# Gate products and ranks moved to a bank of the scores, and a new order of the main loop

## Chip, core and metric

One Trainium2 chip, one of its cores. The metric is the device time in microseconds (us) from one launch of the kernel, the median of several runs. TensorE does the matmuls, VectorE, ScalarE and GpSimd (POOL) the rest, SyncE (SP) starts most transfers. Each engine works through its own queue in order and waits on semaphores for the others.

## What is computed

64 sequences of 128 tokens, 64 features. A token stage (embedding, weighted neighbours, a small network with layer norm and SiLU), attention with eight heads of 32 under a mask that lets a query see the odd keys before it and its own, and a mixture of 16 experts of which each token takes two. The reference, cut:

```python
weighted = where(adj & ~eye, rel_dist, 0)
x = concatenate([atom_embed[ids], einsum('bij,bjd->bid', weighted, neighbor_embed[ids]) * w_rd])
h = silu(layernorm(x @ w1 + b1) * gamma + beta) @ w2 + b2
h = h + attention(_layernorm(h))      # allowed = (j < i) & (j % 2 == 1) | (i == j)
logits = einsum('bsd,de->bse', _layernorm(h), gate_w) + gate_b
top_probs, top_idx = top_k(softmax(logits), 2)          # normalised to sum 1
hidden = silu(einsum('bsd,edh->bseh', y, w1)) * einsum('bsd,edh->bseh', y, w2)
h = h + einsum('bseo,bse->bso', einsum('bseh,eho->bseo', hidden, w3), dispatch)
```

## The kernel before

The kernel has two parts. In the first, a loop runs over 16 groups g of four sequences (NG = 16, GB = 4). Its bodies for groups 0 and 1 are written out, those of 2 to 13 are a hardware loop (Fori) on TensorE and ScalarE, and 14 and 15 are written out again, 15 in an order of its own; VectorE's and GpSimd's hardware loops have slightly other limits. At a loop's end each engine jumps back. The second part takes the tokens sorted by expert, 128 at a time, through the experts; the change leaves it alone.

No scheduler is at work: on each engine body(g) lists steps by hand, and several groups overlap in it. The steps, by name:

- Token stage of g + 1 or g + 2: on GpSimd mask_cast, mask_product and mask_own make the weights (tile weighted) and one_hots the one-hot ids; on TensorE tok_weighted transposes the weights into ps_g0, tok_embed and tok_neighbors accumulate in ps_tok, tok_z transposes the normalised rows into ps_g0, h_bias and tok_w2 give the stage's result in ps_tok. ScalarE evicts (tok_wt, tok_nbr), squares (tok_squares, tile sq_a), takes rstd as Ln and Exp (rs_a), and makes the sigmoid from an Exp, a Ln and an Exp (tok_exp, tok_sigmoid, tile en); VectorE sums (tok_stats), scales (tok_norm, tile z_tok) and multiplies (tok_silu, tok_gated).
- h_squares, h_stats, rstd (rs_b), y_norm: the layer norm ahead of the attention, tile y_tok. turn_y transposes it into ps_g1; high_parts and whole_y evict, split_y subtracts; keys (ps_g0 and ps_g1, tile g_sb), even_qk (k_even), products (qk_prod) and values (v_odd, v_even) follow.
- Attention of g in two passes p of two sequences: scores into the two banks of ps_scores, row_maxima, diagonal, own_max (tile row_max), softmax (VectorE subtracts, ScalarE takes the exp, tile probs), turn_probs (probs_t), attend and own_key into ps_z, denominators, normalize (zn), turn_z (zt), project_out, add_attention (resid).
- Gate of g - 1: gate_squares, rstd (rs_c), gate_norm (y2), on TensorE gate_y (two transposes) and gate (two small matmuls), on VectorE gate_logits, gate_first and gate_second (maximum, compare, first index, one-hot, each waiting for the one before; tiles lg, mx, eq, rk, oh), picked_sums, on TensorE rank, then slot_base, slots, weigh_picks. GpSimd's fill copies the rows, route adds the picks up for the next rank, and send writes the rows to their slots in DRAM with eight indirect transfers.

The first part uses eight banks of PSUM: ps_tok, ps_pt, ps_g0, ps_g1, two of ps_scores and two of ps_z. The gate's transposes and logits (gate_bank, line 286) share ps_g1 with turn_y, keys and values, and the ranks share ps_g0 with keys and tok_weighted. So turn_y waits for the first pick step of group g - 2 (line 743), and keys for its slot_ready (line 754). SP loads the pairs of group g once the product of g - 1 is done, and the ids once one_hots of g - 1 is.

## Time and profile before

| | us |
|---|---|
| median of 3 runs (678.03 to 678.68) | 678.57 |
| the profiled execution | 679.21 |
| its span, first to last instruction | 677.4 |
| TensorE busy in it | 571.1 (84%) |
| VectorE busy | 411.4 (61%) |
| ScalarE busy | 353.9 (52%) |
| GpSimd busy | 377.7 (56%) |

The main loop runs from about 38 to 433 us of the span, the sorting of the last group and the first reloads until about 460, the experts until the end. Busy time alone does not tell a limit: matmuls are pipelined, so the starts of TensorE's instructions are read rather than their ends, and a wait is read as the idle time in brackets at the end of a row, with what ended it.

### The profile page before, as it was taken

How to read it: one execution, taken by the hardware profiler on the slowest of the kernel's cores; microseconds unless marked ns; L12 is line 12 of the kernel's file. 1: busy time of each engine (PE TensorE's matmuls, PEld its weight loads, DVE VectorE, ACT ScalarE, POOL GpSimd, SP SyncE). 2: the span in 40 equal slices, each digit the busy share in tenths (PEclk: the TensorE clock that was granted, in tenths of full speed). 3: DMA queues.
4: the chain of work that ended last, by engine and by line, in shares of the span. 5: the costliest groups of instructions: out<-in, count | busy, mean ns of one | idle time of the engine just before them, and what ended most of it. 6: DMA issues, size and time to landing. Idle time of an engine off the chain costs nothing.

```text
span 677.4 us, 15578 instructions
## 1 busy us (share of the span) xinstructions
PE 571.1 (84%) x3943; PEld 443.8 (66%) x3944; DVE 411.4 (61%) x1133; ACT 353.9 (52%) x851; POOL 377.7 (56%) x484
## 2 busy tenths in 40 slices
PE   3879999999999999999999998887987888889700
PEld 2557877777777777777777776535666676668500
DVE  4665887877877887787787787623433334333205
ACT  1346876786686686686676685303433334332300
POOL 6621244744744754654664545451777777777750
PEclk9969999999999999999999999997999979795955
DMA  3940110210210210220120000022252222220028
GB/s 76 188 77 1 32 47 11 56 45 10 55 47 8 55 49 7 55 51 13 46 59 12 16 25 23 21 54 46 59 178 60 58 60 57 57 49 28 26 74 317
DMA packets 74755, 37.43 MB, mean 55 GB/s; under 512 B 54054, under 2 KB 66726, under 8 KB 74598
## 3 DMA queue, kind: packets, MB, share of 16 engines
q1 hardware_dynamic: 63382, 25.44, 16.8%
q0 software_dynamic: 8704, 9.06, 4.1%
q10 hardware_dynamic: 2640, 2.58, 1.2%
q8 instruction: 14, 0.23, 0.1%
q14 instruction: 15, 0.12, 0.1%
HBM read 22.73 MB, written 14.32 MB: 55 GB/s over the span
## 4 chain that ended last, share of the span: by engine, by line
PE 64%; DVE 16%; issue 9%; ACT 5%; DMA 3%; POOL 2%; DVEq 1%; SPq 0%; ACTq 0%; POOLq 0%
PE bank L647 22%; PE ps_z L647 17%; PE ps_scores L647 10%; PE bank L828 3%; PE bank L1090 3%; PE bank L1062 3%; PE bank L863 2%; PE bank L718 2%; ACT probs_t L1274 2%; DMA ew_high<-expert_out 1%; ACT g_sb L1242 1%; POOL expert_out L637 1%; PE bank L695 1%; DVE parts_t L1625 1%; DVE lg L1757 1%
## 5 line engine op out<-in xcount | busy, mean ns | idle before, releaser
L637 POOL DMA_INDIRECT expert_out<-y_rows,ends x144 | 139.8, 971 | 61.8 <-issue 40.4
L593 POOL DMA_INDIRECT sorted_rows<-rows,slot_u x120 | 120.2, 1002 | 47.5 <-issue 38.1
L457 POOL TENSOR_TENSOR weighted<-rel_sb,adj_f 128x512 f32<-128x512 f32 x16 | 24.1, 1506 | 90.9 <-PE bank L695 90.7
L647 PE MATMUL ps_z<-v_odd,probs_t 128*128 128x66 f32 x496 | 60.8, 275 | 0.0
L647 PEld LDWEIGHTS ps_z<-v_odd,probs_t 128*128 128x128 f32 x496 | 58.7, 191 | 0.6
L1274 ACT ACTIVATE probs_t<-bank 128x512 f32<-128x512 f32 x64 | 38.1, 597 | 30.2 <-PE bank L828 28.1
L1436 ACT ACTIVATE x_t<-bank 128x512 fp32r<-128x512 f32 x36 | 21.5, 597 | 59.3 <-PE bank L1062 59.3
L1257 ACT ACTIVATE v_odd<-bank 64x128 f32<-64x128 f32 x128 | 35.2, 275 | 26.3 <-PE bank L647 25.1
L647 PE MATMUL bank<-ew_sb,probs 128*128 x288 | 45.4, 307 | 1.3 <-ACT probs L1442 0.9
L1653 DVE TENSOR_REDUCE row_max<-ps_scores 128x16 f32<-128x1024 f32 x32 | 39.0, 1218 | 12.0 <-PE ps_scores L647 12.0
L1957 DVE TENSOR_TENSOR g_sb<-probs_t,ps_scores 128x512 f32<-128x512 f32 x18 | 12.4, 688 | 54.9 <-ACT probs_t L1449 54.9
L647 PEld LDWEIGHTS bank<-ew_sb,probs 128*128 128x128 f32 x288 | 40.7, 217 | 5.4 <-issue 2.8
L472 POOL TENSOR_SCALAR one_hot<-ids_sb,atom_no 100x512 bf16<-100x512 int32 x16 | 26.4, 1650 | 31.7 <-PE bank L647 21.3
L1957 DVE TENSOR_TENSOR g_sb<-probs_t,ps_z 128x512 f32<-128x512 f32 x18 | 12.4, 688 | 49.5 <-ACT probs_t L1449 49.5
L647 PE MATMUL ps_scores<-ew_high,x_t 128*128 x72 | 29.2, 405 | 14.5 <-issue 8.9
L1669 DVE TENSOR_TENSOR probs<-ps_scores,row_max 128x1024 f32<-128x1024 f32 x32 | 38.9, 1215 | 2.8 <-DVE row_max L1661 2.7
L828 PE MATMUL bank<-ident,probs 128*128 128x128 f32 x256 | 39.8, 278 | 0.6 <-ACT probs_t L1274 0.5
L647 PE MATMUL ps_z<-wo_sb,zt 128*128 128x128 f32 x248 | 37.8, 288 | 0.0
L647 PE MATMUL ps_scores<-g_sb,y_t 64*128 64x256 f32 x256 | 37.6, 413 | 0.0
L1242 ACT ACTIVATE g_sb<-bank 128x512 f32<-128x512 f32 x32 | 17.4, 595 | 36.4 <-PE bank L647 36.4
L1265 ACT ACTIVATE probs<-probs 128x1024 f32<-128x1024 f32 x32 | 33.8, 1057 | 4.1 <-DVE probs L1669 3.7
L828 PEld LDWEIGHTS bank<-ident,probs 128*128 128x128 f32 x256 | 29.0, 142 | 10.2 <-issue 7.0
(274 smaller groups left out, 1497.8 us busy)
## 6 DMA issues: line engine op xcount, KB each, us to landing
pads<-sorted_rows SPq DMA_DIRECT2D x142, 33.0 KB
rel_sb<-_fside_BSS_rel_dist_dram SPq DMA_DIRECT2D x32, 128.0 KB
ids_sb<-in_x_dram SPq DMA_DIRECT2D x16, 200.0 KB
expert_out<-y_rows,ends POOLq DMA_INDIRECT x144, 2.2
ew<-in_L_ffn_w_dram SPq DMA_DIRECT2D x4, 512.0 KB, 9.9
out_dram<-resid SPq DMA_DIRECT2D x32, 64.0 KB
resid<-out_dram ACTq DMA_DIRECT2D x1, 2048.0 KB
sorted_rows<-rows,slot_u POOLq DMA_INDIRECT x120
```

What stands on the lines that cost most here:

```text
L472: pool.tensor_scalar(one_hot[:].rearrange("p b (two t) -> p b two t", two=2), ids_sb[:].rearrange("p b (t two) -> p b two t", two=2), atom ...
L593: pool.indirect_dma_start(sorted_rows, bass.IndirectOffsetOnAxis(ap=at[:, k, b:b + 1], axis=0), src[:, k, b, :], None).then_inc(rows_sent, 16)
L637: pool.indirect_dma_start(expert_out, bass.IndirectOffsetOnAxis(ap=ends[:, q, u, 1:2].bitcast(U32), axis=0), y_rows[:, q, u, :], None).the ...
L647: return pe.matmul(out, lhsT, rhs, start=start, stop=stop, skip_group_check=True)
L828: last = pe.transpose(bank[:, j * P:(j + 1) * P], probs[:, p, c, at:at + P], ident[:])
L1242: act.activation(g_sb[:, 2 * i:2 * i + 2, :, :].rearrange("p r b k -> p (r b k)"), ps_g[i][:], ACT.Copy).then_inc(g_ready[i], 1)
L1257: act.activation(v_odd[i * HALF:(i + 1) * HALF, b, :, i, 0:DH], odd[:, :, i, :], ACT.Copy)
L1265: act.activation(q, q, ACT.Exp).then_inc(p_ready[p], 1)
L1274: act.activation(probs_t[:, b % 2, :, :].rearrange("p j t -> p (j t)"), probs_bank(g, b)[:], ACT.Copy)\
L1653: dve.tensor_reduce(row_max[:, p, :], s, AXX, ALU.max).then_inc(max_step[p], 1)
L1669: dve.tensor_tensor(probs[:, p, :, :].rearrange("p c (h k) -> p (c h) k", h=H), s, bc(row_max[:, p, :], HALF), ALU.subtract).then_inc(sub_ ...
L1957: dve.tensor_tensor(hidden[:, q % 2, :, :], silu[:, q % 2, :, :], h2, ALU.mult).then_inc(hid_ready[q % 2], 1)
```

## The change

The gate's transposes, logits and ranks of groups 0 to 13 go to the first bank of ps_scores, between the use of scores(g, 1) and the next scores(g + 1, 0); the waits go with them. On all engines the body is in another order: turn_z(g, 1), values(g, 3) and tok_z of the next group move across the body's boundary, keys and even_qk are split up, tok_weighted goes from the middle of a body to the end of the one before. The prologue and group 15's body follow. Counts and shapes of the instructions stay.

The diff, cut to the banks, the waits, GpSimd's body, TensorE's prologue and the beginnings and ends of the others:

```diff
         def gate_bank(g):
-            return ps_tok if isinstance(g, int) and g >= NG - 2 else ps_g1
+            return ps_tok if isinstance(g, int) and g >= NG - 2 else ps_scores[:, 0, :]
...
             def body(g):
 
                 if there(g, 2):
-                    mask_product(g + 2)
-                if there(g, -2):
-                    fill(g - 2)
-                if there(g, 2):
+                    one_hots(g + 2)
                     mask_own(g + 2)
                 if there(g, -2):
                     send(g - 2, 0, 4)
+                if there(g, 3):
+                    mask_cast(g + 3)
+                if there(g, -2):
                     send(g - 2, 4, 8)
                 if there(g, 3):
-                    one_hots(g + 3)
+                    mask_product(g + 3)
                 if there(g, -1):
+                    fill(g - 1)
                     route(g - 1)
-                if there(g, 3):
-                    mask_cast(g + 3)
...
                 wait(pe, y_ready, g + 1)
                 wait(pe, v_ready[3], g)
-                wait(pe, pick_step, 12 * (g - 2) + 1)
...
                 if i == 0:
                     wait(pe, gz_ready, g + 1)
-                    wait(pe, slot_ready, g - 1)
...
                 if p == 0:
                     wait(pe, sub_ready[1], g)
+                    wait(pe, pick_step, 12 * (g - 2) + 1)
+                    wait(pe, slot_ready, g - 1)
...
                 else:
-                    wait(pe, v_ready[3], g + 2)
+                    wait(pe, sub_ready[1], g + 2)
                 pair_transposes(gate_bank(g), y2).then_inc(y2_psum, 1)
...
                 wait(pe, before_ready, g)
-                if there(g, 2):
-                    wait(pe, gz_ready, g + 3)
-                    wait(pe, exp_ready, 3 * (g + 2) + 1)
-                else:
+                if gate_bank(g) is ps_tok:
                     wait(pe, slot_ready, g)
-                at = (ps_g0 if there(g, 2) else ps_tok)[:, 384:384 + GB * NE]
+                at = gate_bank(g)[:, 384:384 + GB * NE]
...
             even_qk(0, 0)
+            values(0, 0)
             pe.wait_ge(dve_const, QKV_AT)
             even_qk(0, 1)
-            values(0, 0)
+            values(0, 2)
+            values(0, 1)
+            tok_weighted(1)
...
                 scores(g, 0)
-                values(g, 2)
+                if there(g, -1):
+                    turn_z(g - 1, 1)
+                if there(g, 1):
+                    tok_neighbors(g + 1)
                 diagonal(g)
-                values(g, 1)
-                if there(g, 1):
-                    tok_weighted(g + 1)
+                values(g, 3)
                 if there(g, -1):
                     project_out(g - 1, 1)
                 if there(g, 1):
-                    tok_neighbors(g + 1)
+                    tok_z(g + 1)
+                    h_bias(g + 1)
                 scores(g, 1)
...
+                turn_z(g, 1)
+                if there(g, 2):
+                    tok_squares(g + 2)
+                    rstd(g + 2, ss_a, rs_a, a_stats, a_rstd, z_ready)
+                if there(g, 1):
+                    values(g + 1, 3)
+                if there(g, 2):
+                    tok_exp(g + 2)
+                    tok_sigmoid(g + 2)
...
             rstd_last = lambda g: rstd(g, ss_c, rs_c, c_stats, c_rstd, y2_ready)
+            softmax(g, 0)
+            own_softmax(g, 0)
             gate_squares(g - 1)
-            softmax(g, 0)
+            turn_probs(g, 0)
             rstd_last(g - 1)
-            own_softmax(g, 0)
+            turn_probs(g, 1)
             gate_y(g - 1)
-            turn_probs(g, 0)
-            turn_probs(g, 1)
             softmax(g, 1)
...
                 row_maxima(g, 0)
+                if there(g, 1):
+                    tok_stats(g + 1)
                 diagonal(g)
                 own_max(g, 0)
+                if there(g, 1):
+                    tok_norm(g + 1)
                 softmax(g, 0)
```

What stands in the queues, without the waits. First TensorE at the end of body 1, before: two attends, the five rank matmuls, own_key, then the keys (bank stands for the four single banks).

```order
L647 MATMUL ps_z<-v_odd,probs_t 128x66 x8
L647 MATMUL bank<-picked,before 128x64
L647 MATMUL bank<-picked_all,ones_b 128x64
L647 MATMUL bank<-picked,ones_b 128x48
L647 MATMUL bank<-picked,ones_b 128x32
L647 MATMUL bank<-picked,ones_b 128x16
L647 MATMUL ps_z<-pv_even,ident 64x264 x2
L647 MATMUL bank<-parts_t,a_high 128x256
```

The same place after: from the last attend to the end of the body.

```order
L645 MATMUL ps_z<-v_odd,probs_t 128x66 x4
L645 MATMUL ps_scores<-picked,before 128x64
L645 MATMUL ps_scores<-picked_all,ones_b 128x64
L645 MATMUL ps_scores<-picked,ones_b 128x48
L645 MATMUL ps_scores<-picked,ones_b 128x32
L645 MATMUL ps_scores<-picked,ones_b 128x16
L645 MATMUL ps_z<-pv_even,ident 64x264 x2
L645 MATMUL bank<-qkv_high,parts_t 128x256
L645 MATMUL bank<-qkv_low,parts_t 128x256
L693 MATMUL bank<-ident,weighted 128x128 x4
L995 UNCONDITIONAL_BRANCH
```

The keys have moved ahead of the attends; a pair of values and the transposes of the weights stand between own_key and the jump. ScalarE around the second softmax exp of body 1 before (en is the token stage's sigmoid, probs the softmax):

```order
L1274 ACTIVATE probs_t<-bank 128x512
L1217 ACTIVATE en<-bank,film 128x256
L1274 ACTIVATE probs_t<-bank 128x512
L1222 ACTIVATE en<-en 128x256
L1224 ACTIVATE en<-en 128x256
L1257 ACTIVATE v_odd<-bank 64x4x32 x2
L1259 ACTIVATE v_even<-bank 64x8x32
L1265 ACTIVATE probs<-probs 128x1024
```

ScalarE around the end of body 1 after, with the first exp of body 2:

```order
L1280 ACTIVATE zt<-bank 128x512
L1185 ACTIVATE sq_a<-bank 128x256
L1209 ACTIVATE rs_a<-ss_a,eps_col 128x4
L1211 ACTIVATE rs_a<-rs_a 128x4
L1257 ACTIVATE v_odd<-bank 64x4x32 x2
L1259 ACTIVATE v_even<-bank 64x8x32
L1217 ACTIVATE en<-bank,film 128x256
L1222 ACTIVATE en<-en 128x256
L1224 ACTIVATE en<-en 128x256
L1392 UNCONDITIONAL_BRANCH
L1392 ISA
L1265 ACTIVATE probs<-probs 128x1024
```

The sigmoid of the token stage has moved from between the two exps of a group to the place ahead of the first, on the other side of the jump. VectorE at the beginning of body 1 before:

```order
L1653 TENSOR_REDUCE row_max<-ps_scores 128x16
L1638 COPY diag_s<-bank 64x2x8 x2
L1661 TENSOR_TENSOR row_max<-row_max,diag_s 64x16
L1669 TENSOR_TENSOR probs<-ps_scores,row_max 128x1024
L1712 TENSOR_TENSOR resid<-ps_z,resid 128x256
L1677 TENSOR_TENSOR p_diag<-diag_s,row_max 64x8 x2
```

And after:

```order
L1656 TENSOR_REDUCE row_max<-ps_scores 128x16
L1590 TENSOR_REDUCE ss_a<-sq_a 128x4
L1641 COPY diag_s<-bank 64x2x8 x2
L1664 TENSOR_TENSOR row_max<-row_max,diag_s 64x16
L1595 TENSOR_TENSOR z_tok<-bank,rs_a 128x256
L1672 TENSOR_TENSOR probs<-ps_scores,row_max 128x1024
```

The sum of the token stage's squares and its scaling stand ahead of the subtraction.

## Rows read from the trace of the kernel before

**Rows 1.** The page: busy time by engine, and the first part's sends
```profile
PE 571.1 (84%) x3943; PEld 443.8 (66%) x3944; DVE 411.4 (61%) x1133; ACT 353.9 (52%) x851; POOL 377.7 (56%) x484
...
L593 POOL DMA_INDIRECT sorted_rows<-rows,slot_u x120 | 120.2, 1002 | 47.5 <-issue 38.1
```

**Rows 2.** Busy time by stretch, TensorE: stretch, us, busy (instructions), clock, DMA
```profile
40.00:42.00 2.00, 2.00 (x11) 0.50 0.00 0
...
338.36:363.31 24.95, 23.50 (x183) 1.00 0.17 43
```

**Rows 3.** Timeline of TensorE, starts of scores(g, 0): start, us, instruction
```profile
37.58 0.61 PE L647 MATMUL ps_scores<-causal,ident_b 128*128 128x512 bf16 x2
...
65.11 0.61 PE L647 MATMUL ps_scores<-causal,ident_b 128*128 128x512 bf16 x2
...
89.09 0.59 PE L647 MATMUL ps_scores<-causal,ident_b 128*128 128x512 bf16 x2
...
363.31 0.59 PE L647 MATMUL ps_scores<-causal,ident_b 128*128 128x512 bf16 x2
...
411.24 0.28 PE L647 MATMUL bank<-qkv_low,parts_t 128*128 128x256 f32 x1
411.36 0.60 PE L647 MATMUL ps_scores<-causal,ident_b 128*128 128x512 bf16 x2
```

**Rows 4.** Timeline of TensorE across a body's boundary, waits in brackets
```profile
228.25 0.63 PE L863 MATMUL bank<-ident,zn 128*128 128x128 f32 x4 [0.41 <-ACT probs_t L1274]
228.72 0.83 PE L647 MATMUL bank<-table_b,one_hot 100*128 100x128 bf16 x12
229.57 0.23 PE L647 MATMUL ps_z<-bo_rows,ones_row 65*128 65x128 bf16 x1
...
230.69 0.60 PE L828 MATMUL bank<-ident,probs 128*128 128x128 f32 x4
...
233.84 0.20 PE L647 MATMUL bank<-picked,before 128*128 128x64 bf16 x1 [0.28 <-DVE picked L1766]
...
234.90 0.36 PE L647 MATMUL bank<-parts_t,a_high 128*128 128x256 f32 x1 [0.18 <-DVE slot L1798]
...
238.21 0.28 PE L647 MATMUL bank<-qkv_low,parts_t 128*128 128x256 f32 x1
238.63 0.59 PE L647 MATMUL ps_scores<-causal,ident_b 128*128 128x512 bf16 x2
...
240.22 0.39 PE L647 MATMUL bank<-qkv_high,parts_t 128*128 128x256 f32 x1
...
243.51 1.10 PE L647 MATMUL bank<-nbr,weighted_t 128*128 128x64 f32 x8
```

**Rows 5.** Timeline of ScalarE in the same body
```profile
244.65 0.38 ACT L1185 ACTIVATE sq_a<-bank 128x256 f32<-128x256 f32 x1
...
247.32 0.56 ACT L1217 ACTIVATE en<-bank,film 128x256 f32<-128x256 f32 x1
...
250.48 1.06 ACT L1265 ACTIVATE probs<-probs 128x1024 f32<-128x1024 f32 x1
```

**Rows 6.** Timeline of VectorE, y_norm and the first subtraction
```profile
230.28 0.68 DVE L1615 TENSOR_TENSOR y_tok<-resid,rs_b 128x504 f32<-128x504 f32 x1 [0.88 <-ACT rs_b L1211]
...
242.40 1.23 DVE L1669 TENSOR_TENSOR probs<-ps_scores,row_max 128x1024 f32<-128x1024 f32 x1 [0.23 <-DVE row_max L1661]
```

**Rows 7.** Timeline of VectorE, instructions beside GpSimd's and without
```profile
43.87 1.29 DVE L1677 TENSOR_TENSOR p_diag<-diag_s,row_max 64x8 f32<-64x8 f32 x2
...
231.36 0.64 DVE L1757 SCALAR_TENSOR_TENSOR lg<-oh,lg 128x64 f32<-128x64 f32 x1
...
404.98 0.21 DVE L1757 SCALAR_TENSOR_TENSOR lg<-oh,lg 128x64 f32<-128x64 f32 x1
```

**Rows 8.** Timeline of TensorE, the first values matmul
```profile
37.23 0.39 PE L647 MATMUL bank<-qkv_high,parts_t 128*128 128x256 f32 x1 [2.35 <-DVE qk_prod L1630]
```

**Rows 9.** Timeline of VectorE, the second row maxima of group 15
```profile
419.65 1.22 DVE L1653 TENSOR_REDUCE row_max<-ps_scores 128x16 f32<-128x1024 f32 x1
```

More of the change, by code:

```diff
@@ L955, in body @@
                 if there(g, 1):
-                    tok_z(g + 1)
-                values(g, 3)
+                    tok_w2(g + 1)
                 turn_probs(g, 1)
@@ L960, in body @@
                 attend(g, 1)
+                own_key(g, 0)
                 if there(g, 1):
-                    h_bias(g + 1)
-                own_key(g, 0)
+                    turn_y(g + 1)
                 if there(g, -1):
                     gate_y(g - 1)
-                if there(g, 1):
-                    tok_w2(g + 1)
                 turn_probs(g, 2)
+                if there(g, 2):
+                    tok_embed(g + 2)
                 if there(g, -1):
                     gate(g - 1)
+                if there(g, 1):
+                    keys(g + 1, 0)
                 turn_z(g, 0)
-                if there(g, 2):
-                    tok_embed(g + 2)
+                if there(g, 1):
+                    keys(g + 1, 1)
+                    even_qk(g + 1, 0)
+                turn_probs(g, 3)
                 project_out(g, 0)
-                turn_probs(g, 3)
                 if there(g, 1):
-                    turn_y(g + 1)
+                    values(g + 1, 0)
+                    even_qk(g + 1, 1)
                 attend(g, 2)
+                if there(g, 1):
+                    values(g + 1, 2)
                 attend(g, 3)
@@ L983, in body @@
                 if there(g, 1):
-                    keys(g + 1, 0)
-                    keys(g + 1, 1)
-                    even_qk(g + 1, 0)
-                    even_qk(g + 1, 1)
-                turn_z(g, 1)
-                if there(g, 1):
-                    values(g + 1, 0)
+                    values(g + 1, 1)
+                if there(g, 2):
+                    tok_weighted(g + 2)
             body(0)
@@ L999, in _ @@
             scores(g, 0)
-            values(g, 2)
+            turn_z(g - 1, 1)
             diagonal(g)
-            values(g, 1)
+            values(g, 3)
             project_out(g - 1, 1)
             scores(g, 1)
-            gate_y(g - 1)
             turn_probs(g, 0)
             turn_probs(g, 1)
+            gate_y(g - 1)
+            attend(g, 0)
             gate(g - 1)
-            attend(g, 0)
-            values(g, 3)
             attend(g, 1)
@@ L1367, in body @@
                 if there(g, 1):
-                    keys(g + 1, 0)
                     keys(g + 1, 1)
-                    even_k(g + 1, 0)
+                turn_probs(g, 3)
+                if there(g, 1):
+                    values(g + 1, 0)
+                    even_k(g + 1, 1)
                 if there(g, 2):
                     tok_nbr(g + 2)
-                if there(g, 1):
-                    even_k(g + 1, 1)
-                if there(g, -1):
-                    gap(g - 1)
-                if there(g, 1):
-                    values(g + 1, 0)
-                turn_z(g, 1)
                 if there(g, 1):
```

118 lines of the change are left out of this document (59 added, 59 removed).

## Prediction, made before the changed kernel was timed

> **What bounds the kernel now.** The page first [rows 1]: TensorE is busy 84% of the span, VectorE 61%, ScalarE 52%. In one body of the loop, 338.36 to 363.31, TensorE is busy 23.50 of 24.95 us at a granted clock of 1.00 [rows 2], so there is no slow clock to win back there. Then TensorE's timeline, where each body begins with scores(g, 0) [rows 3]: group 0 at 37.58 us, group 1 at 65.11, group 15 at 411.36. From 89.09 to 363.31 eleven bodies pass, 24.93 us each; the bodies of groups 1, 13 and 14, which do not jump back to the loop's head, take 23.98 and twice 24.03. These fifteen bodies are 374 of the 677 us, and the change touches little else.
>
> TensorE shows only 1.45 us idle in a body, but its steps fit together worse than that. Start to start [rows 4]: four fp32 transposes 0.44 to 0.47, the embedding 0.85, project_out 1.12, two attends 1.79 to 1.97, own_key 0.60, scores 1.59, a pair of values matmuls 0.34, neighbours 0.94. From these and the fp32r steps (0.12 per matmul, 0.1 more after another kind), I add up 22.7 us of TensorE work per body, the jump included; the other 2.2 are waits and the restarts behind them. Two are visible at the end: the rank matmuls wait for picked, and keys, which reuse ps_g0, wait for slot. Two more sit at turn_probs and tok_z and at the turn_z that waits for the eviction before it. The jump itself costs TensorE 0.30: scores starts 0.42 after the last values matmul (238.21 to 238.63) [rows 4], in an unrolled body 0.12 (411.24 to 411.36) [rows 3].
>
> **The banks.** The gate's transposes, logits and ranks go from ps_g1 and ps_g0 to the first bank of ps_scores; counts and shapes stay, so it costs nothing by itself. It takes two waits from the path: turn_y no longer waits for the last logits, keys not for slot. Slot is now awaited by the next scores(g, 0), with own_key, values and tok_weighted (0.60 + 0.34 + 0.47 = 1.41 us) between rank and it, against slot_base's 0.23 and two hand-overs of about 0.06: hidden. Behind that wait would stand all of TensorE. The old waits stood in the 6.65 us from turn_z(g, 0) to keys (228.25 to 234.90), with 0.28 and 0.18 idle seen and restarts behind them [rows 4]. The unrolled bodies are 0.9 shorter than the others, 0.3 of it the jump; the other 0.6 I put down to this stretch, whose picks run slower while POOL sends [rows 7].
>
> **The order, followed through one body.** I walk the new order with durations of the old trace, zero at scores(g, 0), and 0.05 us for a hand-over where nothing else is said.
> TensorE: scores 1.59, turn_z(g-1, 1) to 2.06, neighbours' last result 2.06 + 1.10 = 3.16 [rows 4]. Then the a chain [rows 5]: squares 0.38 on ScalarE, sum 0.42 on VectorE, Ln 0.30, Exp 0.21, z_tok 0.41, five hand-overs: 5.11. TensorE needs diagonal 0.81, values 0.34 and project_out 1.12 until 5.27, so tok_z runs at 5.27, h_bias after it, and scores(g, 1) waits. On VectorE the softmax subtraction stands behind sums, diagonal, own_max and z_tok: 5.02, plus 1.23 [rows 6], ends at 6.25, so TensorE idles some 0.55.
> ScalarE: tok_z's result 5.71, then exp 0.56, Ln 0.41 and Exp 0.42 with hand-overs until 7.23, all ahead of the softmax exp, which was ready at 6.3 [rows 5]. That exp, 1.06, comes behind the jump on ScalarE. No row prices that jump; bounds 0 and TensorE's 0.30, I take 0.30 since it is the nearest row. Exp ends at 8.56, turn_probs(g, 0) starts at 8.62 where TensorE was ready at 7.9: 0.7 idle.
> Then turn_probs 0.44, tok_w2's result 1.03 later: 10.09. h_squares to 10.52, its sum on VectorE to 10.99, the second subtraction to 12.13. Beside it ScalarE evicts two banks (0.60 each) and makes rstd of b by 12.25. y_norm 0.68 ends 12.93, split_weights 0.34, gate_norm to 13.60, and gate_y starts at 13.66 [rows 6]; turn_y just before it waits about 0.1 and gate_y 0.2.
> From gate_y TensorE runs through: 0.28 gate_y, 0.44 turn_probs, 0.85 embedding, 0.45 gate, 0.58 keys, 0.47 turn_z, 0.58 keys, 0.55 even_qk, 0.44 turn_probs, 1.12 project_out, 0.34 values, 0.55 even_qk, 0.90 attend, 0.34 values, 0.90 attend, 0.22 rank, 0.60 own_key, 0.34 values, 0.47 tok_weighted = 10.42, and 0.30 jump. **A loop body takes 24.38**. In this half VectorE finishes picked near 21.5 to 22.1 by whether POOL is still sending (below), TensorE reaches rank at 22.4; products come in time as well. An unrolled body loses both jumps (0.6): 23.75.
>
> So eleven bodies gain 0.55 each, 6.0 us, and three gain 0.25 to 0.3, 0.8 us: **6.8 us in the loop**. Waits of 2.2 go and 1.6 come back elsewhere.
>
> **POOL.** Its queue is now one_hots, mask_own, four sends, mask_cast, four sends, mask_product, fill, route. Product waits for tok_weighted(g+2), the last step of the body, so it runs across the boundary, then fill, route and one_hots until about 5.0, mask_own until 5.6, sends until about 17. A send is 1.00 busy and 0.40 idle in the mean [rows 1], eight are 11.2 us; the next product is due at 24. Six us of slack, and the loads behind it (SP's queue: pairs, ids, then store_base) have 8 us or more. Not on the path. What changes is who meets whom. In the old trace the second pick's scalar_tensor_tensor takes 0.64 while POOL sends and 0.21 when it doesn't, and p_diag, two instructions, takes 1.29 beside a mask product against 0.73 or less in the loop [rows 7]. In the new order the picks run with POOL idle (gain up to 0.4, hidden behind TensorE), but own_max (0.17) falls beside one_hots, 3.4 to 5.0. Bounds: 0 from the picks that ran at 0.23 to 0.38 beside one_hots, 0.45 if it is held until 5.0. Either way the subtraction ends by 6.7, scores(g, 1) by 8.4, still before the 8.62 that ScalarE sets, so I take 0.
> The Trainium skill, "SBUF — State Buffer", section "SBUF: two separate sides", says that a VectorE instruction with two SBUF inputs and a GpSimd one that reads SBUF lock each other out for the whole instruction. The mask product row agrees, the picks beside one_hots do not (they ended before one_hots did); by the rule the body would be about 0.1 longer, 1 us in all.
>
> **The start.** Before, values(0, 0) waits 2.35 us for the products that stand behind VectorE's out_weights, and scores(0, 0) follows at once [rows 3, 8]. Now values(0, 0), even_qk(0, 1), values(0, 2), values(0, 1) and tok_weighted(1) stand ahead of it, each behind an eviction of the one before: values 0 evicted 38.7, second k_even 39.0, products 39.5, values 2 evicted 40.35, tok_weighted to 41.5 at half clock. Scores(0, 0) at about 41.2, 3.6 later. The work isn't new (it stood in the body before), so a part comes back: group 0's waits for weighted_t (0.80) and turn_z (0.78) go. I find scores(1, 0) 1 us later than before, if the clock recovers when it did; it is at 0.50 between 40 and 42 [rows 2], after TensorE had idled, and here it idles longer. With 4 us more of low clock at half speed it is 3. I take **2 us lost**; bounds 0 and 4.
>
> **The end.** In the last body rstd of c for group 14 now stands on ScalarE behind turn_probs(15, 0), and gate_norm stands on VectorE ahead of row_maxima(15, 1). That reduce started 8.29 after scores(15, 0) (411.36 to 419.65) [rows 3, 9]. Now: exp ends 7.2, turn_probs' result 8.35, its eviction 9.0, Ln and Exp 9.4, gate_norm 9.9, reduce at 9.83. VectorE is packed from there to the last slot, so **1.5 us lost** (0 to 2) before the last eight sends. The expert part, 230 us, stays.
>
> **The sum.** The profiled execution took 679.21 (span 677.4 and 1.8 around it), 0.64 above the median of 678.57. 679.2 - 6.8 + 2 + 1.5 = 675.9; less 0.64 gives **675.3 us**.
>
> **The rivals.**
> A, a larger gain: TensorE gets near its own floor. If the idle times at scores(g, 1) and turn_probs(g, 0) mostly close (ScalarE's jump free, hand-overs overlapping), a body takes 23.4 in the loop and 23.1 outside: 11 x 1.5 + 3 x 0.9 = 19.2, less 3.5 at the ends: 663. For it: 22.7 of work; VectorE's own row is 25.3 busy in 32 us, about 20 in a body. Against: the a chain and softmax exp on ScalarE are serial by their waits.
> B, slower: the chain through tok_exp, softmax exp, h_squares and y_norm is longer than walked. It crosses engines some twelve times; if a held own_max, SBUF meetings at slots and weigh_picks (which now run beside product and fill) and late hand-overs add 0.6 a body, bodies take 24.98 and 24.35: 0.6 and 1.0 us lost, plus 3.5 at the ends: 683.7. It decides from 0.24 a body (3.3 us over 14). For it: VectorE stands at 20 of 24 us in strict order, and each wait put first in its queue delays all behind. Against: TensorE's old waits were as long, and those are gone.
> C, no change: the loop gains 0.25 a body, and start and end take it back, at 678.5. What speaks for it is the low clock at the start.
>
> **How the numbers follow.** Forecast (669 to 677) 0.40, A 0.18, C 0.14, B 0.28. The range 664 to 684 takes in most of A and B. A measurement here tells about 0.2%, 1.4 us, from no change. Faster by more: 0.40 + 0.18 = 0.58; within: 0.14; slower: 0.28.
>
> **What would show it.** In the trace of the changed kernel: starts of scores(g, 0) 24.4 apart in the loop and 23.75 outside; no wait of keys on slot and none of rank on picked; an idle time of about 0.5 before scores(g, 1) on the subtraction and about 0.7 before turn_probs(g, 0) on ScalarE's exp; y_norm waiting for rs_b; scores(0, 0) near 41.2; row_maxima(15, 1) 9.8 after scores(15, 0). Wrong would be: a body above 24.7, or one below 23.8 (then these chains overlap), or a start more than 4 us late.

## The result, and the profile after

| | before | after |
|---|---|---|
| median of 6 runs, us | 678.57 (677.94 to 680.04) | 675.2 (671.17 to 675.87) |
| ratio, 95% interval | | 0.9935 (0.9913 to 0.9957) |
| the profiled execution, its span | 679.21, 677.4 | 674.84, 672.8 |
| scores(0, 0) starts | 37.58 | 40.44 |
| scores(1, 0) starts | 65.11 | 67.36 (row 67.57) |
| scores(15, 0) starts | 411.36 | 400.04 (row 400.25) |
| the last slots (slot_last) start | 442.42 | 437.48 |

Faster by 0.65%, at the predicted 675.3, but two terms of its sum missed by about 7 and 5 us. From scores(1, 0) to scores(15, 0) the kernel gains 346.25 - 332.68 = 13.6 us (predicted 6.8). Before that it loses 2.2 (predicted 2), from scores(15, 0) to the last slots 37.44 - 31.06 = 6.4 (predicted 1.5), and in the experts 0.3.

Each scores begins with two matmuls named causal. In the traces of the kernel after and of experiments 1 to 4 the record of the first one is missing at every scores(g, 0) but that of group 0, while both weight loads are there. The weight loads (PEld) and TensorE at group 8:

```profile
233.24 0.21 PEld L645 LDWEIGHTS ps_scores<-causal,ident_b 128*128 128x128 bf16 x2
...
233.56 0.38 PE L645 MATMUL ps_scores<-causal,ident_b 128*128 128x512 bf16 x1
```

From the first causal matmul to the first that reads g_sb it is 0.52 us where both records are there, and 0.31 here, so the true start is 0.21 before the row. Below, times "after scores" count from the true start; the rows stand as the profile has them.

The page of the kernel after, the rows that answer to [rows 1]:

```profile
PE 573.5 (85%) x3920; PEld 452.9 (67%) x3944; DVE 401.1 (60%) x1133; ACT 354.7 (53%) x851; POOL 372.5 (55%) x484
...
L593 POOL DMA_INDIRECT sorted_rows<-rows,slot_u x120 | 117.8, 982 | 43.0 <-issue 35.1
```

One body as in [rows 2], and two stretches of the last body, TensorE: stretch, us, busy (instructions), granted clock, DMA:

```profile
329.14:353.04 23.90, 22.95 (x182) 1.00 0.18 45
...
405.90:409.20 3.30, 3.14 (x11) 1.49 (x12) 1.51 (x6) 1.46 (x3) 2.68 (x3) 0.50 0.28 66
415.90:426.30 10.40, 10.21 (x51) 8.27 (x47) 6.30 (x24) 2.33 (x7) 1.75 (x4) 0.51 0.02 6
```

(In the last two the columns are TensorE, its weight loads, VectorE, ScalarE, GpSimd.) The body is 1.05 shorter, half of it idle time (1.45 to 0.95). In the last body and just behind it the clock stands at 0.50, the lower of its two levels, in these two stretches, 13.7 us together; before it was 1.00 there throughout.

TensorE's timeline, starts of scores(g, 0), against [rows 3]:

```profile
67.57 0.38 PE L645 MATMUL ps_scores<-causal,ident_b 128*128 128x512 bf16 x1
...
90.85 0.38 PE L645 MATMUL ps_scores<-causal,ident_b 128*128 128x512 bf16 x1
...
114.15 0.38 PE L645 MATMUL ps_scores<-causal,ident_b 128*128 128x512 bf16 x1
...
353.04 0.38 PE L645 MATMUL ps_scores<-causal,ident_b 128*128 128x512 bf16 x1
...
400.25 0.38 PE L645 MATMUL ps_scores<-causal,ident_b 128*128 128x512 bf16 x1
```

From 114.15 to 353.04 ten bodies pass, 23.89 each; groups 1, 2 and 14 take 23.28, 23.30 and 23.31. Inside the body of group 8, which begins at 233.35, the rows that the walk spoke of (TensorE, ScalarE, VectorE, GpSimd):

```profile
238.95 0.44 PE L716 MATMUL bank<-ident,z_tok 128*128 128x128 f32 x2
...
240.08 0.60 PE L645 MATMUL ps_scores<-causal,ident_b 128*128 128x512 bf16 x2 [0.47 <-DVE probs L1672]
...
241.91 0.66 PE L826 MATMUL bank<-ident,probs 128*128 128x128 f32 x4 [0.16 <-ACT probs L1265]
...
247.17 0.44 PE L716 MATMUL ps_scores<-ident,y 128*128 128x128 f32 x2
...
240.48 0.42 ACT L1224 ACTIVATE en<-en 128x256 f32<-128x256 f32 x1
240.81 1.05 ACT L1265 ACTIVATE probs<-probs 128x1024 f32<-128x1024 f32 x1
...
234.80 0.42 DVE L1775 TENSOR_SCALAR ex<-ex 128x4 f32<-128x4 f32 x1 [0.67 <-ACT ex L1303]
...
236.32 1.23 DVE L1656 TENSOR_REDUCE row_max<-ps_scores 128x16 f32<-128x1024 f32 x1 [0.34 <-issue]
...
238.24 0.19 DVE L1664 TENSOR_TENSOR row_max<-row_max,diag_s 64x16 f32<-64x16 f32 x1
238.47 0.42 DVE L1595 TENSOR_TENSOR z_tok<-bank,rs_a 128x256 f32<-128x256 f32 x1
238.81 1.21 DVE L1672 TENSOR_TENSOR probs<-ps_scores,row_max 128x1024 f32<-128x1024 f32 x1
...
237.68 1.61 POOL L472 TENSOR_SCALAR one_hot<-ids_sb,atom_no 100x512 bf16<-100x512 int32 x1 [0.33 <-issue]
```

The two waits of TensorE are where they were expected, 0.47 and 0.16 (forecast 0.5 and 0.7); gate_y comes 13.82 after scores (13.66). ScalarE's exp starts with no gap behind the sigmoid, across its jump.

### The profile page after: what moved, and what is told of

Its sections match the earlier page's. It is cut to its first block, busy times and chain, and to the rows that moved or that the text cites. A ratio compares the mean times of both kernels' runs of the same rounds, so it can differ in the third digit from the quotient of the medians.

```text
span 672.8 us, 15531 instructions
## 1 busy us (share of the span) xinstructions
PE 573.5 (85%) x3920; PEld 452.9 (67%) x3944; DVE 401.1 (60%) x1133; ACT 354.7 (53%) x851; POOL 372.5 (55%) x484
## 4 chain that ended last, share of the span: by engine, by line
PE 65%; ACT 11%; issue 9%; DVE 6%; POOL 4%; DMA 3%; SPq 1%; DVEq 0%; ACTq 0%; POOLq 0%
PE bank L645 20%; PE ps_z L645 15%; PE ps_scores L645 12%; PE bank L826 5%; PE bank L1090 3%; PE bank L1062 3%; PE bank L861 3%; ACT probs L1265 2%; PE bank L742 2%; DMA ew_high<-expert_out 1%; DVE y_tok L1618 1%; ACT en L1217 1%; PE bank L693 1%; ACT resid L1197 1%; ACT v_odd L1257 1%
## 5 line engine op out<-in xcount | busy, mean ns | idle before, releaser
L593 POOL DMA_INDIRECT sorted_rows<-rows,slot_u x120 | 117.8, 982 | 43.0 <-issue 35.1
L645 PE MATMUL ps_z<-v_odd,probs_t 128*128 128x66 f32 x496 | 62.6, 274 | 0.3
L645 PE MATMUL bank<-ew_sb,probs 128*128 x288 | 47.0, 315 | 1.6 <-ACT probs L1445 0.9
L645 PEld LDWEIGHTS bank<-ew_sb,probs 128*128 128x128 f32 x288 | 42.5, 225 | 5.6 <-issue 3.2
L826 PE MATMUL bank<-ident,probs 128*128 128x128 f32 x256 | 41.4, 286 | 3.4 <-ACT probs L1265 3.4
L645 PE MATMUL ps_scores<-ew_high,x_t 128*128 x72 | 28.8, 401 | 13.7 <-issue 9.9
L645 PE MATMUL ps_scores<-g_sb,y_t 64*128 64x256 f32 x256 | 39.1, 427 | 0.0
L645 PEld LDWEIGHTS ps_scores<-g_sb,y_t 64*128 64x128 f32 x256 | 23.5, 198 | 16.6 <-issue 14.8
L645 PE MATMUL ps_z<-ew_high,x_t 128*128 x72 | 28.9, 402 | 6.5 <-ACT x_t L1439 5.2
```

The costliest lines, as they stand in the source:

```text
L593: pool.indirect_dma_start(sorted_rows, bass.IndirectOffsetOnAxis(ap=at[:, k, b:b + 1], axis=0), src[:, k, b, :], None).then_inc(rows_sent, 16)
L645: return pe.matmul(out, lhsT, rhs, start=start, stop=stop, skip_group_check=True)
L826: last = pe.transpose(bank[:, j * P:(j + 1) * P], probs[:, p, c, at:at + P], ident[:])
```

## The experiments

Times are medians, ratios are to the kernel before in the same batch (677.9 to 679.3). "Tail" is from the true start of scores(15, 0) to the start of the last slots' cast, "loop" from scores(1, 0) to scores(15, 0). Except for experiment 1 all kernels start from the changed one.

**1. The banks without the order.** Before, with

```diff
-            return ps_tok if isinstance(g, int) and g >= NG - 2 else ps_g1
+            return ps_tok if isinstance(g, int) and g >= NG - 2 else ps_scores[:, 0, :]
```

and the waits moved as in the change.

> The old order of all engines, with only the banks and their waits changed: gate products and ranks of groups 0 to 13 in the first bank of the scores, turn_y and keys without their waits on the gate, scores with them. My theory (prediction): the waits cost 0.6 us in each loop body and little outside it, so a loop body takes about 24.3 us (before 24.93), the time about 671.5 to 673 and the order as such brings nothing beyond it. Rival: the gain lies in the order (11 bodies at 23.9) and the banks only make it possible; then loop bodies stay at 24.7 to 24.95 and the time at 676 to 679. A third way: scores(g + 1, 0), now behind slot, waits in the old order, where rank stands three steps ahead of it, and the time is above 680.

678.42, ratio 0.999 (0.997 to 1.001). The loop takes 345.36, 0.9 less than before. TensorE in one body and at its end:

```profile
336.84:361.69 24.85, 23.25 (x181) 1.00 0.17 43
...
232.57 0.20 PE L647 MATMUL ps_scores<-picked,before 128*128 128x64 bf16 x1 [0.21 <-DVE picked L1763]
...
237.54 0.38 PE L647 MATMUL ps_scores<-causal,ident_b 128*128 128x512 bf16 x1 [0.56 <-issue]
```

Keys run on without a wait, and the body is 0.1 shorter, not 0.6. Two things ate the gain. The rank's wait for picked is still there (0.21 against 0.28), so that from turn_z(g, 0) to keys only 0.31 is gained (6.34 against 6.65). And 0.21 of it stands again 4 us later, ahead of scores(g, 0): of the 0.56 in the row 0.21 is the missing record, the other 0.35 stands against 0.14 before. In the written-out bodies this step has not grown (0.14 from the last values matmul to scores, 0.12 before), so the new idle time goes with the jump. The profile names no releaser, and slot, the new condition, had been read at 233.34; what makes it is not shown. My 0.6 for these waits falls; the gain lies in the order, or in both together.

**2. The last body: rstd first.** The changed kernel with

```diff
-            turn_probs(g, 0)
             rstd_last(g - 1)
+            turn_probs(g, 0)
```

> The changed kernel with one edit in group 15's body: on ScalarE rstd of the gate (group 14) stands ahead of turn_probs(15, 0) instead of behind it. Theory 1, the tail is long because VectorE's gate_norm and with it row_maxima(15, 1) wait for rs_c: row_maxima(15, 1) comes at about 8.3 to 9 us after scores(15, 0) instead of 11.0, and the tail from scores(15, 0) to the last slot shrinks by 1.5 to 2.5 of 37.2 us; the time is about 673. Theory 2, the low clock of TensorE in the tail is what costs: row_maxima comes earlier, but the tail stays within 0.7 us of 37.2 and the time within 0.7 of 675.2.

671.14, ratio 0.9891 (0.9858 to 0.9924). row_maxima(15, 1) comes 8.99 after scores(15, 0) (11.24 in the kernel after), the tail is 31.57 instead of 37.44. But in this run the clock is 1.00 in the whole tail:

```profile
402.54:407.54 5.00, 4.22 (x32) 1.00 0.03 10
407.54:412.54 5.00, 4.08 (x31) 1.00 0.22 53
412.54:417.54 5.00, 3.93 (x33) 1.00 0.07 20
417.54:422.54 5.00, 4.31 (x38) 1.00 0.02 5
```

So this run alone doesn't separate the wait from the clock.

**3. The last body: TensorE kept busy.** The changed kernel with keep_streaming (128 x 512 matmuls whose results nobody reads) in four idle places, with waits for the banks that they write:

```diff
+            keep_streaming(ps_tok[:], 3)
             diagonal(g)
...
+            keep_streaming(ps_tok[:], 2)
             scores(g, 1)
...
+            keep_streaming(ps_g1[:], 5)
             gate_y(g - 1)
...
+            keep_streaming(ps_g1[:], 4)
             turn_probs(g, 2)
```

> The changed kernel with fourteen matmuls of no use put into the idle places of TensorE in group 15's body (three ahead of diagonal, two ahead of scores(15, 1), five ahead of gate_y, four ahead of turn_probs of the next step), 128 x 512 each into banks that are free. Theory 2, idle TensorE lets its clock fall and that costs the tail about 3 us: the granted clock is 1.00 from 400 to 430 us, the tail about 34 us instead of 37.2, the time about 672. Theory 1, waits on ScalarE and VectorE make the tail: the clock may rise, the tail stays within 1 us of 37.2 or gets longer by what the matmuls hold up, the time 674 to 677.

671.41, ratio 0.9888 (0.9863 to 0.9914), tail 32.42. The same two stretches, then VectorE at gate_norm, first of this run and then of the kernel after:

```profile
405.90:409.20 3.30, 3.25 (x21) 1.00 0.28 62
415.90:426.30 10.40, 8.40 (x61) 1.00 0.09 21
```

```profile
409.32 0.45 DVE L1747 TENSOR_TENSOR y<-resid,rs_c 128x256 f32<-128x256 f32 x1 [1.52 <-ACT rs_c L1218]
409.69 1.21 DVE L1663 TENSOR_REDUCE row_max<-ps_scores 128x16 f32<-128x1024 f32 x1
```

```profile
410.93 0.43 DVE L1740 TENSOR_TENSOR y<-resid,rs_c 128x256 f32<-128x256 f32 x1 [2.95 <-ACT rs_c L1211]
411.28 1.22 DVE L1656 TENSOR_REDUCE row_max<-ps_scores 128x16 f32<-128x1024 f32 x1
```

This separates them. The order of ScalarE is as in the change, with matmuls only added, and 5.0 of the 6.4 us are back. With the clock up, row_maxima(15, 1) comes 9.84 after scores(15, 0) (predicted 9.8) and the tail is 1.36 longer than before (predicted 1.5). At half clock the wait for rs_c doubles, since rs_c stands behind the eviction of turn_probs, and that behind scores(15, 1), which take 3.0 us instead of 1.6.

One trace alone could be luck, since the clock differs from run to run; the others bear this one out in part. The seven traces in which TensorE and ScalarE have the last body of the change (the kernel after, experiments 4 to 9) all show a stretch at 0.50 in the tail, and tails of 34.1 to 37.9 us. Of the three with experiment 2's edit and no matmuls (2, 10, 11) two do. The two with the matmuls (3 and 12) do not. That idle time alone decides the clock is not shown: in experiment 2 TensorE has the same idle times up to scores(15, 1) as in the kernel after (0.78 and 0.51) and the clock stays up, and in the kernel before it idles longer there:

```profile
417.37 0.60 PE L647 MATMUL ps_scores<-causal,ident_b 128*128 128x512 bf16 x2 [1.65 <-DVE probs L1669]
```

**4. weigh_picks' input earlier.** The changed kernel, ScalarE:

```diff
+                if there(g, -1):
+                    gap(g - 1)
                 if there(g, 1):
                     values(g + 1, 2)
                     values(g + 1, 1)
...
-                if there(g, -1):
-                    gap(g - 1)
```

> The changed kernel with ScalarE's step gap(g - 1) (tile ex, which VectorE's weigh_picks waits for, ahead of row_maxima(g, 0)) moved ahead of values(g + 1, 1), in all bodies. Theory: VectorE's row_maxima comes 1.0 us later than its input because weigh_picks waits for ex; with it earlier row_maxima(g, 0) starts at 1.7 to 2.2 us after scores(g, 0) instead of 2.76, and the wait of scores(g, 1) for the subtraction (0.47) goes. If that wait sets the body, a body takes about 23.5 instead of 23.9 and the time is about 670 to 671. Rival: the chain behind it (softmax exp on ScalarE, turn_probs) is set by the sigmoid of the token stage on ScalarE; then scores(g, 1) comes earlier and TensorE waits the same time longer at turn_probs(g, 0), bodies stay at 23.85 to 23.9 and the time within 0.7 of 675.2.

674.62, ratio 0.9932 (0.9905 to 0.9959), bodies 23.90. VectorE no longer waits for ex; it is held instead. VectorE, then GpSimd:

```profile
237.14 1.18 DVE L1776 TENSOR_SCALAR ex<-ex 128x4 f32<-128x4 f32 x1
...
239.41 1.23 DVE L1657 TENSOR_REDUCE row_max<-ps_scores 128x16 f32<-128x1024 f32 x1 [0.34 <-issue]
```

```profile
236.79 1.50 POOL L457 TENSOR_TENSOR weighted<-rel_sb,adj_f 128x512 f32<-128x512 f32 x1 [7.12 <-PE bank L693]
```

An addition on 128 x 4 takes 1.18 us and ends with GpSimd's product (238.29), and row_maxima comes 2.97 after scores (236.44) as in the kernel after. The edit did nothing to what it aimed at, so it doesn't tell the two theories apart.

**5. weigh_picks a body later.**

```diff
                 own_sub(g, 0)
+                if there(g, -2):
+                    weigh_picks(g - 2)
...
                 normalize(g, 1)
-                if there(g, -1):
-                    weigh_picks(g - 1)
```

> The changed kernel with VectorE's weigh_picks (four small instructions behind ScalarE's ex, ahead of row_maxima(g, 0) in the changed kernel) moved a body later, behind own_sub(g, 0) of the next group. Theory S, which moving ex earlier left standing (bodies stayed at 23.9): the body is set by the chain tok_z, exp, ln, exp on ScalarE, softmax exp, turn_probs(g, 0); then row_maxima comes 0.8 to 1.2 us earlier, the wait of scores(g, 1) for the subtraction (0.47) goes, and nearly the same appears at turn_probs(g, 0), bodies 23.85 to 23.9, the time within 0.7 us of the changed kernel. Rival: what sets the body is VectorE's strict order (second row maxima and subtraction, y_norm, turn_y); then it all moves up, a body takes 23.4 to 23.6 and the time is 4 to 6 us below the changed kernel's.

681.66, ratio 1.0048 (1.003 to 1.0065), loop bodies 24.55. Neither theory had that. row_maxima does come 1.71 after scores(g, 0) (237.82) instead of 2.97, but z_tok comes at 5.12 as before: own_max, just ahead of it, now takes 0.54 instead of 0.19, so the gain ends there (experiment 9 shows why). VectorE, then TensorE:

```profile
239.53 1.22 DVE L1656 TENSOR_REDUCE row_max<-ps_scores 128x16 f32<-128x1024 f32 x1 [0.92 <-PE ps_scores L645]
241.45 0.42 DVE L1590 TENSOR_REDUCE ss_a<-sq_a 128x4 f32<-128x256 f32 x1 [0.70 <-ACT sq_a L1185]
...
242.37 0.54 DVE L1664 TENSOR_TENSOR row_max<-row_max,diag_s 64x16 f32<-64x16 f32 x1
242.94 0.42 DVE L1595 TENSOR_TENSOR z_tok<-bank,rs_a 128x256 f32<-128x256 f32 x1
```

```profile
248.24 0.63 PE L826 MATMUL bank<-ident,probs 128*128 128x128 f32 x4 [0.35 <-ACT probs_t L1274]
...
252.47 0.44 PE L716 MATMUL ps_scores<-ident,y 128*128 128x128 f32 x2 [0.43 <-DVE y L1740]
```

The four small instructions, which cost nothing where they stood, now delay hs and resid behind them, with resid ScalarE's gate_squares and the evictions behind it, and both waits of TensorE above are new. So weigh_picks stood in slack, and the place 6 us on has none.

**6. tok_w2 ahead of turn_probs(g, 0),** on top of 5.

```diff
+                if there(g, 1):
+                    tok_w2(g + 1)
                 turn_probs(g, 0)
-                if there(g, 1):
-                    tok_w2(g + 1)
```

> The kernel with weigh_picks late, and in addition TensorE's tok_w2(g + 1) ahead of turn_probs(g, 0) instead of behind it. By theory S turn_probs(g, 0) is the step that waits for ScalarE's softmax exp; with tok_w2 ahead of it the wait is filled with 0.94 us of work that is ready, and the chain through h_squares to y_norm starts up to 1 us earlier: bodies 23.4 to 23.6, the time 4 to 6 us below the changed kernel's. Rival: the body is set elsewhere (y_norm and turn_y behind VectorE's second subtraction), bodies stay at 23.8 to 23.9.

696.33, ratio 1.0269 (1.0241 to 1.0298), bodies 25.67, a miss by far. Waits of TensorE in one body: 0.48 at scores(g, 1), 0.47 at tok_w2 for hs, 0.78 at the next turn_probs for ScalarE, 0.44 at turn_y, 0.43 at gate_y. hs wasn't ready, and turn_probs(g, 0), which was, stood behind it. Built on kernel 5, it doesn't tell what the swap would do alone.

**7. The start: biases first.** In six kernels whose start up to these biases is that of the change (experiments 2, 4, 5, 6, 8, 9) scores(0, 0) begins at 41.5 to 43.6 us, in the kernel after and in 3 at 40.44 and 40.66. VectorE at the scaled biases in one of the six (experiment 2), then GpSimd:

```profile
22.04 0.46 DVE L1558 TENSOR_SCALAR qkv_t<-bias_col 128x2 f32<-128x2 f32 x1
...
22.68 1.40 DVE L1558 TENSOR_SCALAR qkv_t<-bias_col 128x2 f32<-128x2 f32 x1
...
24.26 0.61 DVE L1558 TENSOR_SCALAR qkv_t<-bias_col 128x2 f32<-128x2 f32 x1
```

```profile
22.57 1.49 POOL L457 TENSOR_TENSOR weighted<-rel_sb,adj_f 128x512 f32<-128x512 f32 x1
24.04 1.60 POOL L472 TENSOR_SCALAR one_hot<-ids_sb,atom_no 100x512 bf16<-100x512 int32 x1
```

The edit scales the biases in three instructions ahead of the six reads of PSUM.

> The changed kernel with one edit ahead of the loop: the six VectorE instructions of 2 elements that scale the biases (0.15 us each when alone) are three that stand ahead of the six reads of PSUM, instead of one behind each. In two runs of kernels with the same prologue the loop began 2.5 to 3 us later than in the changed kernel's (scores(0, 0) at 42.96 and 43.62 us instead of 40.44), and in both one of the six took 1.40 us and two took 0.6, beside GpSimd's mask product and one-hot. Theory: these small instructions are held by GpSimd's and delay everything behind them; ahead of those two GpSimd instructions they cost 0.15 each, qkv_t is done at 22.2 or earlier, scores(0, 0) comes at 40.2 or earlier, and the time is 1 to 3 us below the changed kernel's, with less spread. Rival: the shift comes from the loads or the launch; then scores(0, 0) stays between 40 and 43.5 and the time within 0.7 us of the changed kernel's.

671.7, ratio 0.9899 (0.987 to 0.9927). The nine instructions take 1.9 us in all (21.15 to 23.03), where the twelve took 4.5 in experiment 2 (21.12 to 25.67), and scores(0, 0) starts at 39.05. The loop is unchanged (332.64). The theory holds for the six kernels, not for the spread (4.4 us), and not for all of the gain: in the kernel after qkv_t was done at 22.85 too, yet its scores(0, 0) comes 1.4 later. There TensorE works at half speed in between. Four streaming matmuls, first in the kernel after, then in this one:

```profile
28.26 1.91 PE L645 MATMUL bank<-causal,ident_b 128*128 128x512 bf16 x4
```

```profile
26.90 1.03 PE L645 MATMUL bank<-causal,ident_b 128*128 128x512 bf16 x4
```

The granted clock reads 1.00 from 24 to 30 us in both. The four kernels with this edit (7, 10, 11, 12) all have 1.03 here; of the ten others nine have 1.91 and one (experiment 1) 1.03. So the speed goes with the edit; why, no run shows.

**8. The start: TensorE kept busy.** keep_streaming five times ahead of values(0, 0), three ahead of tok_z and two ahead of scores(0, 1) in group 0.

> The changed kernel with ten matmuls of no use (128 x 512, banks that are free) in the idle places of TensorE at the start: five ahead of values(0, 0), three ahead of tok_z and two ahead of scores(0, 1) in group 0's body. Theory: TensorE idles 2.8, 0.6, 0.8 and 0.9 us there, its granted clock is 0.50 from 38 to 44 and 47.7 to 54 us, and that makes scores(1, 0) late; kept busy, the clock stays at 1.00 and scores(1, 0) comes 24 us after scores(0, 0) instead of 27.1, so the time is 3 to 5 us below the changed kernel's. Rival: the waits on ScalarE and VectorE set the pace there; scores(1, 0) stays 26.5 to 27.1 behind and the time within 0.7 us.

671.99, ratio 0.9899 (0.9869 to 0.993), range 668.16 to 677.57, and the profiled run, of span 675.5, is the slowest of the six. In its trace the clock is 0.50 from 40 to 52 us: it falls over 3 us after the first five matmuls have ended, and the last five run at it; and scores(1, 0) comes 26.99 after scores(0, 0) (26.92 without). The first five leave 1.73 us idle behind them. What the trace shows speaks for the rival, the median against it; I leave open what this edit does.

**9. VectorE's loop written out.**

```diff
-            with dve.Fori(3, NG - 1) as g:
+            for g in range(3, NG - 1):
                 body(g)
```

> The changed kernel with VectorE's loop over groups 3 to 14 written out; the other engines keep their loops. In the changed kernel the body of group 2, in which only TensorE and ScalarE jump, takes 23.30 us, and those in which VectorE jumps too take 23.90; row_maxima(g, 0) has 0.34 us ahead of it there that nothing but VectorE's own sequencer explains. Theory: VectorE's jump costs a body 0.6 us, TensorE's and ScalarE's nothing; then all bodies take 23.3 and the time is 6 to 7 us below the changed kernel's, 668 to 669. Rival: the difference belongs to GpSimd's loop, which begins at group 3 too, or to group 2's missing gate work; then bodies stay at 23.85 to 23.9. A third: the longer code is fetched late and stretches, the time above 676.

669.8, ratio 0.9861 (0.9839 to 0.9883). The loop takes 328.79, 3.9 less; most bodies take 23.60, neither 23.3 nor 23.9:

```profile
303.90:327.50 23.60, 22.89 (x184) 1.00 0.15 40
```

So VectorE's jump is worth 0.3 a body, half of the difference to group 2. Its 0.34 of "issue" ahead of row_maxima is gone, but that is not where the gain lies: z_tok still comes at 5.12 and scores(g, 1) at 6.73. The gain shows behind them, 0.13 by gate_y and 0.25 by the rank. The rest of the difference stands at own_max. VectorE and GpSimd, in group 2 and then in group 8 of this kernel:

```profile
96.38 0.18 DVE L1664 TENSOR_TENSOR row_max<-row_max,diag_s 64x16 f32<-64x16 f32 x1
...
95.82 1.61 POOL L472 TENSOR_SCALAR one_hot<-ids_sb,atom_no 100x512 bf16<-100x512 int32 x1
```

```profile
237.60 0.55 DVE L1664 TENSOR_TENSOR row_max<-row_max,diag_s 64x16 f32<-64x16 f32 x1
...
237.39 1.61 POOL L472 TENSOR_SCALAR one_hot<-ids_sb,atom_no 100x512 bf16<-100x512 int32 x1 [0.33 <-issue]
```

Own_max ends 0.74 and 0.76 after one_hots began. So it does in the bodies of groups 2 to 12 of the kernel after and of experiments 5 and 9 (0.74 to 0.76), while its own length goes from 0.17 to 0.56. GpSimd's loop puts a jump (0.33) ahead of one_hots, own_max and z_tok are 0.37 later for it, and the body with them: in this kernel z_tok comes at 4.75, 5.02, 5.12 and 4.89 after scores in groups 2, 3, 4 to 12 and 13, and these bodies take 23.28, 23.51, 23.60 and 23.38. This is why experiment 5 gained nothing at the head of the body. In the kernel after, VectorE alone would end own_max at nearly the same moment (in group 13 one_hots come 0.2 earlier there and own_max does not), so there both would have to go. All this is read from the traces; no edit of GpSimd's order tested it. The tail is 34.1 instead of 37.4, by fewer us at low clock.

**10 to 12. Put together.** Kernel 10 is 9, 7 and 2; 11 adds out_weights behind the first two products; 12 adds the matmuls of 3.

> The changed kernel with three edits: VectorE's loop written out, the biases scaled ahead of the reads of PSUM, rstd of the gate ahead of turn_probs(15, 0) in the last body. If they are independent and each gives what it gave or is expected to give alone (6.6, 3.5, 4.1), the time is 661 us, the loop bodies 23.3, the tail 31.4. Rival: the clock falls again in the tail or the start, since earlier engines wait in other places; then 664 to 668.

663.2, ratio 0.9761 (0.9737 to 0.9784): scores(0, 0) at 39.08, loop 328.74, tail 32.21, with 4 us in which the clock fell (0.64).

> The kernel with these three edits, and in addition VectorE's out_weights (eleven instructions, 3.1 us) behind the first two products instead of ahead of them; TensorE waits for it at project_out instead of ahead of scores(0, 0). Theory: values(0, 0) waits 2.83 us in the changed kernel only because the products stand behind out_weights; it then starts 2 to 2.5 us earlier, scores(0, 0) too, and the time is 2 to 3 us below the kernel without this edit. Rival: out_weights then delays row_maxima(0, 0) or the low clock takes it back, and the time stays within 0.7 us of it.

663.0, ratio 0.9771 (0.9743 to 0.9799). In the trace scores(0, 0) starts 1.97 earlier and scores(1, 0) 2.86, but the tail takes 33.11, with scores(15, 1) at half clock. The medians don't tell the two kernels apart.

> The kernel with four edits (VectorE's loop written out, biases first, rstd of the gate early in the last body, out_weights behind the products), and in addition the fourteen matmuls of no use in group 15's body. In the kernels with three and with four edits TensorE's clock still fell once in that body (granted 0.64 and 0.50 in one stretch of 4 us each) and the tail was 32.4 and 33.3 us, against 31.4 where it did not fall. Theory: kept busy, it stays at 1.00, the tail is 31.4 to 32, and the time is 661 to 662. Rival: the matmuls push back what waits behind them by as much as the clock gives, the tail stays at 32.2 to 33.3 and the time at 662.5 to 663.5.

661.22, ratio 0.9754 (0.9721 to 0.9787): the clock is 1.00 from 392 to 416 us and the tail 31.60. This is the best of all, 2.5% under the kernel before and about 1.8% under the changed one by the ratios; its interval overlaps those of 10 and 11.

## Why the prediction was right, and where its steps were wrong

- **The start, 2 us lost.** Right: 2.25 at scores(1, 0), with scores(0, 0) 2.86 later (forecast 3.6). But the step left out what decides the start from run to run, six small instructions beside GpSimd's product (2.8 us between the kernel after and that of experiment 2), and, as it seems, TensorE's speed there (1.4 us between the kernel after and experiment 7).
- **The waits of turn_y and keys, 0.6 a body.** Wrong by experiment 1: taking them away in the old order gives 0.1. Part of the wait stayed at the rank, and 0.21 of idle time came back at scores(g, 0). The step took a difference between loop and unrolled bodies (0.9) and gave what the jump left to these waits; in experiment 1 the unrolled body of group 1 is as long as before (24.09 against 23.98).
- **The walk of the new body, 24.38 against 23.89.** The order of events is as walked. Up to gate_y two errors hid each other. z_tok comes 5.12 after scores, walked at 4.7, with it tok_z at 5.60 (5.27) and scores(g, 1) at 6.73 (about 6.3): that is GpSimd, below. ScalarE's jump, put at 0.30, costs nothing that shows: turn_probs(g, 0) comes at 8.56 (8.62), in group 2, whose own_max is not late, at 8.22; gate_y at 13.82 (13.66). From gate_y to the next scores I summed 10.72 with the jump; it took 10.08, and here lies the gain that was too small. The start-to-start times were taken from an order in which restarts stand between them: the embedding 0.72 instead of 0.85, turn_z 0.35 instead of 0.47, project_out 1.04 instead of 1.12. And TensorE's jump, put at 0.30, costs nothing that shows behind tok_weighted: from its start to scores it is 0.44 in the loop and outside. In the loop bodies 0.49 each is 5.4 us; the three unrolled ones (23.3 instead of 23.75) add 1.4. That is the 6.8 us by which the loop's gain was too small.
- **VectorE at the head of the body.** I had row_maxima follow its input at once; it stands 1.3 behind it, since weigh_picks is held until GpSimd's product ends, and VectorE's jump takes 0.34. Wrong, but without a price of its own: own_max behind it is held by one_hots until the same moment (experiments 5 and 9).
- **POOL, put at 0.** The queue was as walked, with 7 us of slack, and so it was called not on the path. The bound of 0.45, own_max held by one_hots, is what happened: it ends at 5.08 after scores, and z_tok, the subtraction and scores(g, 1) are 0.4 later than walked. The reason for 0, that ScalarE sets turn_probs(g, 0) anyway, rested on ScalarE's jump, which costs nothing. By group 2 against the loop in experiment 9 it is 0.3 a body. The Trainium skill, "SBUF — State Buffer", section "SBUF: two separate sides", has an exclusive lock between the two engines, held for the whole instruction, if VectorE's has two SBUF inputs or runs in a 2-port mode. The product rows above agree (1.18 for ex, 1.40 for a bias, both until the product ends; they have one input, and whether they run in such a mode no run shows); the one_hots rows don't: own_max is let go 0.75 after one_hots began, and one_hots take 1.61.
- **The end, 1.5 us lost.** The step as such was right: 1.36 with the clock up. It missed that TensorE's clock falls in this order, 5 us. The prediction read the granted clock at the start and in the loop and not in the tail, where before it stood at 1.00, even with a longer idle time (1.65 ahead of scores(15, 1), against 0.51 after).
- **The rivals.** A (a body near 23.4) got part of its way, with 23.9 and 23.3; its condition, that the two idle times mostly close, held for one of them. B decided from 0.24 a body and did not come, but experiment 5 shows it: one step of 0.9 us in VectorE's strict order costs 0.65 a body.

The errors, 6.8 us of gain and 4.9 of loss in the tail with 0.6 at the start and in the experts, largely cancel, and which execution was profiled makes the rest: that the time fell on 675 is luck; that the kernel got faster is not. Open remains what makes the clock fall in one run at scores(15, 1) and in another (experiment 4, with the same last body) only 10 us later.

## What to carry to other kernels

A wait that is removed must be followed to the next thing that is late before it is booked: here, of 0.6 us booked, 0.1 arrived, and 0.2 came back 4 us further on. Where an order is changed, read the granted clock in each stretch, the short tail above all, and ask of every new wait of TensorE whether it lets the clock fall; a few matmuls of no use in the idle places of one body gave back 5 of 6 us. An engine with slack can still set the pace: GpSimd had 7 us of it in a body, and the moment at which its one_hots began set VectorE's. Before a start is read off a row, its records should be counted: one missing matmul moved every start here by 0.21. And a VectorE instruction on two numbers a partition can cost more (1.40 us) than one on a thousand (1.22), if it reads SBUF while GpSimd multiplies: put such ones beside GpSimd's idle time.

## What the runs showed of the hardware

The loop's jump costs by engine: ScalarE none that shows, TensorE 0.30 in the order before and none that shows in the order after, VectorE 0.34 ahead of its next instruction and 0.3 of a body, GpSimd 0.33 ahead of one_hots. GpSimd's 128x512 product held VectorE instructions of 2 and 4 elements a partition for 1.40 and 1.18 us, to its own end. Beside one_hots (1.61 us) own_max took 0.17 to 0.56 and ended 0.74 to 0.76 after one_hots had begun. The clock fell in the tail in nine of ten traces of the changed order without matmuls added there, and in neither of the two with them; TensorE had idled 0.78 and 0.51 us before it fell in the kernel after, and as long in experiment 2, where it did not fall. And a granted clock of 1.00 is no proof of full speed: the same four matmuls took 1.91 and 1.03 us under it.
